# Attention over a software pipeline: VectorE's masking and maximum placed ahead of the add of an older head's output

### Which function is being tuned?

```python
    scores = jnp.einsum('bqhk,bshk->hbqs', q, k) / np.sqrt(K).astype(np.float32)
    scores = jnp.where(scores == 0, jnp.float32(-1000000000.0), scores)
    att = jax.nn.softmax(scores, axis=-1)
    o = jnp.einsum('hbqs,bshd->bqhd', att, v).reshape(b, s, H * D)
    o = o @ Wo + bo
    y = o + x
    # layer norm with gamma and beta, residual; then per row: the best of 8
    # experts by softmax, its gelu network, scaled by the probability
```

### What does the change do?

In each round of VectorE's loop the zero marks and the maximum of head i+2 now come first; the reciprocals and the add of head i-2 come behind them, and the routing steps, which lay between marks and maximum, come behind the add. The low parts stay at the end of the round. Nothing else changes.

```diff
             for i in range(LAST):
+                if i + 2 < LAST:
+                    zero_marks(i + 2)
+                    mask_and_max(i + 2)
                 if i >= 2:
                     if i % 2 == 0:
                         reciprocals(i - 2)
                     add_head(i - 2)
-                if i + 2 < LAST:
-                    zero_marks(i + 2)
                 route(i)
-                if i + 2 < LAST:
-                    mask_and_max(i + 2)
                 kind, *of = FILL_AT.get(i - 1, ("none",))
                 if kind == "queries":
                     query_low(*of, 0)
```

### What does the profiler show before the change?

One profiled execution on the slowest core, in us unless ns is written; L12 is line 12 of the kernel. 1 busy time (PEld: TensorE's weight loads), 2 busy tenths in 40 slices (PEclk: granted clock), 3 DMA queues, 4 the chain that ended last, 5 costly groups with the idle time before them and its releaser, 6 DMA issues. The chain is left out here.

```text
span 583.7 us, 13075 instructions
## 1 busy us (share of the span) xinstructions
PE 532.2 (91%) x4057; PEld 492.5 (84%) x4057; DVE 418.1 (72%) x1249; ACT 360.7 (62%) x862; POOL 184.1 (32%) x406
## 2 busy tenths in 40 slices
PE   5979999999999999999999999999999998159983
PEld 4756999898899899898999899999999997149873
DVE  3357776878889788798897897878888885324332
ACT  2147555567677776776777677676767665226551
POOL 3124211141223322323323313413332334624433
PEclk9679999999999999999999999999999999559998
DMA  8392989481001011011011011011011100065550
GB/s 253 77 176 48 276 194 262 116 253 37 18 26 42 8 34 42 6 36 42 6 37 42 4 37 42 7 38 42 17 28 40 42 7 1 12 205 171 182 205 5
DMA packets 41758, 45.51 MB, mean 78 GB/s; under 512 B 3381, under 2 KB 32607, under 8 KB 41564
## 3 DMA queue, kind: packets, MB, share of 16 engines
q1 hardware_dynamic: 39304, 41.33, 27.3%
q0 software_dynamic: 1792, 3.15, 1.8%
q10 hardware_dynamic: 596, 0.20, 0.2%
HBM read 12.93 MB, written 13.60 MB: 45 GB/s over the span
## 5 line engine op out<-in xcount | busy, mean ns | idle before, releaser
L1231 PE MATMUL O<-V,pT 128*128 128x128 f32 (+1 forms) x1600 | 205.5, 275 | 0.9 <-DVE y_row L921 0.8
L1231 PEld LDWEIGHTS O<-V,pT 128*128 128x128 f32 (+1 forms) x1600 | 191.1, 192 | 1.9 <-issue 1.6
L473 ACT ACTIVATE pT<-PT 128x640 f32<-128x640 f32 x160 | 112.0, 700 | 31.6 <-PE PT L1215 30.9
L465 ACT ACTIVATE prob<-stage,rmax 128x577 f32<-128x577 f32 x160 | 123.3, 771 | 2.5 <-DVE rmax L903 1.4
L903 DVE CUSTOM_DVE_ANT_0 stage<-SL,stage 128x577 f32<-128x577 f32 x160 | 120.7, 754 | 1.1
L896 DVE TENSOR_SCALAR stage<-SL 128x577 f32<-128x577 f32 x160 | 119.7, 748 | 1.7 <-PE SL L1201 1.5
L1201 PE MATMUL SL<-KHL,QS 128*128 128x290 f32 x320 | 119.3, 387 | 1.6 <-DVE KHL L888 1.5
L1215 PE MATMUL PT<-ident,prob 128*128 128x128 f32 (+1 forms) x800 | 115.3, 275 | 1.1 <-ACT V L457 0.6
L921 DVE SCALAR_TENSOR_TENSOR y_row<-O,rden,y_row 128x128 f32<-128x128 f32 x160 | 56.1, 351 | 70.0 <-PE O L1231 64.9
L1215 PEld LDWEIGHTS PT<-ident,prob 128*128 128x128 f32 (+1 forms) x800 | 93.4, 142 | 2.9 <-issue 2.9
L1201 PE MATMUL SL<-KHL,QX 128*128 128x290 f32 x320 | 91.0, 298 | 0.0
(11 more groups left out here) (187 smaller groups left out, 673.4 us busy)
## 6 DMA issues: line engine op xcount, KB each, us to landing
QX<-QS SPq DMA_DIRECT2D x40, 256.0 KB, 3.4
rows_by_expert<-blank SPq DMA_DIRECT2D x8, 1254.0 KB, 13.2
V<-stage SPq DMA_DIRECT2D x25, 322.0 KB, 2.6
stage<-in_x_dram SPq DMA_DIRECT2D x12, 196.0 KB
stage<-in_L_ffn_W_dram SPq DMA_DIRECT2D x1, 2048.0 KB, 11.5
stage<-in_L_tok_W_dram SPq DMA_DIRECT2D x1, 1176.0 KB, 6.0
V<-rows_by_expert SPq DMA_DIRECT2D x17, 66.0 KB, 1.9
h_row<-in_txt_dram SPq DMA_DIRECT2D x4, 256.0 KB, 7.2
```

The costliest lines, as they stand in the source:

```text
L465: nc.scalar.activation(prob[:, g % 2, :], score[:, g % 2, :], ACT.Exp, bias=rmax[:, g % 2:g % 2 + 1], scale=-1.0, accum_out=den[:, g % 4:g ...
L473: nc.scalar.activation(pT[:, g % 2, :], PTf[:, 0:NT * P], ACT.Copy).then_inc(pt_evac, 1)
L1231: last = nc.tensor.matmul(O[:, 0:D], pT[0:n, g % 2, t * P:(t + 1) * P], Vt[b % 2][0:n, t, h * D:(h + 1) * D], start=(t == 0), stop=(t == NX))
```

### How fast was the old version?

| | |
|---|---|
| time, median of 3 runs | 584.63 us (580.62 to 585.59) |
| profiled execution: time, span | 585.34 us, 583.7 us |
| PE, DVE, ACT busy | 532.2 us (91%), 418.1 us (72%), 360.7 us (62%) |
| L921, add of one head's output, DVE | 160 times, 351 ns |
| L896, zero marks, DVE | 160 times, 748 ns |
| L903, maximum, DVE | 160 times, 754 ns |
| DVE L921 waited for PE (L1231), whole span | 64.9 us in 85 waits |
| granted TensorE clock, 120 to 480 us | 1.00 |

### What was predicted before the run?

The prediction took TensorE to set the pace in the attention stage. From 584.6 us it added 11 for query fills and 5 for key fills, took off 5 of gains, giving 596, and settled on 594 us, range 583 to 602.

### What happened to the run time?

The edit cost 2.6% of the run time.

| | before | after |
|---|---|---|
| time, median of 4 runs | 584.75 us | 599.31 us |
| span of the profiled execution | 583.7 us | 600.6 us |
| granted TensorE clock, mean | 0.958 | 0.957 |

The ratio is 1.0255, with a 95% interval of 1.0169 to 1.0341. The work is the same (13075 instructions in both). These are groups of the page after that changed, and behind them two of them as the page before has them: line, engine, operation, count, then busy us, mean ns, then idle us just before them and what ended most of it. Every line of TensorE's code stands one number lower than before (the values are L1230, the fills L1179, L1152 and L1147).

The account below looks back on a forecast made before the run.

Parts of the forecast that it names:

- VectorE's maxima as no obstacle: Attention stage, 120 to 490 us: VectorE's maximum held score weight loads up for only 2.6 us in all.
- the cost lies in rounds with a query or key fill: VectorE's rounds with a fill: the add comes late for the value matmuls, 11 us for queries and 5 us for keys.
- that step of the prediction: Low parts right behind the add must await ScalarE's high parts, making the next add late; key low parts end near 340.4.
- the lateness of one fill: Value matmuls after a fill start late: 0.6 us per query fill, some 0.2 us per key fill with handing over.
- the moves on VectorE: After a query fill: low halves end at 335.8, marks and maximum at 337.35, reciprocals and add at 337.9 us.
- the 19 and 24 counted: Fills expected to pay: nineteen query fills making 11 us, 24 key fills making 5 us.
- It took 5 us off: Gain from maxima freed about 1.5 us earlier: 2.6 us of score weight load waits, perhaps 2 us of region waits.
- The last step: After the sum of 596 us, some lateness is absorbed elsewhere, so 594 us is taken.
- the sum's 596: Whole kernel: 584.6 + 11 for query fills + 5 for key fills - 5 of gains = 596 us.
- The strongest way to the other side: Value matmuls shift back once, other rounds absorb it, only gains remain: 581 us; no chance of its own given.

### Why was the prediction right, and where its sizes were off?

The main cause of the 14.6 us: VectorE takes its instructions in order, and the change put the low query and key parts right behind the add, where the low query parts must await ScalarE, and put marks and maximum (1.55 us) between the low parts and the next add. TensorE's value matmuls need that add, since the output has one buffer in PSUM, and TensorE is the engine that bounds. In the trace of the changed kernel VectorE stood 1.17 us for ScalarE in front of the low query parts, and the value matmuls came about 0.8 us late. Over the span TensorE's idle time ahead of the weight loads of these matmuls went from 1.9 to 23.6 us.

- **What bounds.** The prediction took TensorE as the bound and VectorE's maxima as no obstacle, because they held TensorE up for only 2.6 us. This held: the loss came as new idle time of TensorE ahead of one group, with durations as before.
- **Where it costs.** It said the cost lies in rounds with a query or key fill, and there it lies: from 60 us on, 13.2 us after 16 query fills and 6.2 us after 18 key fills, against 1.0 us in 114 other rounds. Putting the add first again in just the 43 rounds behind low parts gave 585.22 us, the old time; leaving marks and maximum first in just those gave 629.08 us. A cost in every round alike would have given about 595 and 588 us.
- **By what chain.** It said that the low parts stand behind the add and wait for ScalarE, and that this makes the next add late. With query low parts made from constants, so that they wait for nothing, and the new order kept everywhere, the kernel took 587.06 us. For queries the wait is thus shown as needed in the new order. For keys that step of the prediction is not shown, and the trace speaks against it in part: 10 of the 18 late rounds had no wait over 0.05 us ahead of the low key parts, and 6 rounds with a wait of 0.23 to 0.49 us were not late. What is shown for keys is that the order makes them late: with the add first behind low query parts alone, 10.0 us of lateness stood after keys, and with it first behind low key parts too, none. Nor is the wait the only way to a late add: in the 629 us kernel the low query parts did not wait, and the add was late since marks and maximum of two heads lay between two adds.
- **Its size.** The forecast was 594 us, and 599.3 us were measured. The term that was mis-sized is the lateness of one fill: 0.6 us for queries and 0.2 us for keys were forecast, and they measured 0.83 us (13.2 / 16) and 0.35 us (6.2 / 18). For queries the moves on VectorE were placed well: the add was forecast to end 1.2 us after the turning matmuls began, and it ended 1.21 us after (322.99 to 324.20). What the term left out is the handing over from the add to the matmuls, 0.15 us. Fewer fills paid than the 19 and 24 counted, which hid part of that miss by luck. In all it was 19.4 us, not 16.
- **What comes back.** It took 5 us off, 2.6 of them from the waits for the maximum and 2 from waits of fills. Some 4.8 us did come back, shared otherwise. The 11 waits for the maximum that it meant stayed at 2.6 us; but 14 shorter ones, of 0.07 to 0.14 us and 1.6 us in all, were down to one of 0.07 us. In the rounds without a fill 1.6 us came back, in those with one 3.2 us.
- **What is absorbed.** The last step, that some of the lateness would be absorbed elsewhere, 594 us in place of the sum's 596, has no support: over the 160 rounds the stretches ahead of the value matmuls grew by 20.0 us, the others shrank by 4.8 us, and the rounds took 15.2 us more. The strongest way to the other side, a shift once and then 581 us, did not happen; nearly every fill paid anew.

The Trainium skill, "PSUM — Partial Sum Buffer", section "Engine vs sequencer instructions", calls the queues of ScalarE, VectorE and GpSimd "strict FIFO". The trace agrees: the head output was ready at 322.23 us, and its add, behind low parts that waited 1.17 us and behind marks and maximum, began at 323.85.

### What carries over to other kernels?

On an engine that works in order, look at which work hides the wait of which other. Here marks and maximum looked like work that could go anywhere, and they were what VectorE did while ScalarE made the high parts; moved ahead, they left that wait bare and then stood in front of the one result that the bound engine needed. Where an engine has idle time on average (VectorE was busy 72%), reckon the move round by round, from the rounds with extra work, against the next deadline of the engine that has no slack, and add the handing over (0.15 us here). And undoing a reorder only in the rounds that should lose, then only in the others, tells a local cause from a general one with two runs.

### What did the runs show that was not expected?

- Low query parts from two SBUF tiles took 936 ns in the median (678 to 1008), those from PSUM and SBUF 690 ns (683 to 695), with the same shape. All 24 of the 38 that took 847 ns or more ran beside an addition on GpSimd; the 7 with no GpSimd instruction beside them took 678 to 685 ns. The other 7 took 684 ns beside one. That GpSimd is the cause was not tested.
- Two partial restorations of the old order stood 44 us apart: marks first everywhere but behind fills cost nothing (585.22 us), marks first only behind fills cost 44.6 us, three times the full change. A mixed order need not lie between the pure ones.
- Having the maxima earlier gained little. The kernel with the add first again behind low query and key parts had its listed waits for the maximum down from 2.6 to 0.5 us and those of fills from 6.0 to 2.0 us, and paid it back with 7.9 us of lateness in rounds further on, at 585.22 us.
